# 1/sd applied in the rotations, and the maxima, weight splits and LN1 halves put in another order, in a two-layer transformer block on 8 cores

## The chip, the cores and the metric

The kernel runs as one program on all 8 cores of one Trainium2 chip; cores 0 to 3 are one die, cores 4 to 7 the other. Each core has five engines that run their own instruction streams and wait for each other by semaphores: TensorE (PE, matrix products; its weight loads are PEld), VectorE (DVE), ScalarE (ACT), GpSimd (POOL) and SyncE (SP), which here only starts DMA transfers. On-chip data lie in SBUF; products land in PSUM, in 8 banks of 128 partitions by 512 fp32 numbers. The metric is the device time in microseconds of the slowest core.

## The reference, cut to what matters

```
x = x + LN(attention(LN(x)))                       # x: 2 x 512 x 512, fp32
x = x + LN(ffn(LN(x)))
LN(x) = (x - mean) / sqrt(var + 1e-5)

attention: q = x Wq^T (32 heads of 16), k, v = x Wk^T, x Wv^T (8 heads of 16, each for 4 query heads)
           q, k rotated: x cos + rotate_half(x) sin
           softmax(causal(q k^T / 4)) v, then Wo^T
ffn:       gate, up = (x/128) Wg^T, (x/128) Wu^T    # 512 -> 1376
           inter = trunc(clip(silu(gate) * up * 128, -128, 127)) as int8
           trunc(clip(inter Wd^T * 128, -128, 127)) as int8
```

## The kernel before, in words

Four cores share one of the two batch entries. Each core computes K and V for all 512 positions of its entry and the queries of its own 128 positions (every fourth one), so that no core needs another. The four blocks of 128 positions are x[:, t, :], t = 0 to 3; "own" is a second copy of the core's own rows, for the residual.

Stage 1, first normalisation (LN0). For every block VectorE takes bn_stats and bn_aggr (mv holds mean and variance), ScalarE takes the root (`root(t)`, sd), VectorE inverts it (`inverse(t)`) and writes (x - mean)/sd back into x (`normed`). The order on VectorE is written out by hand: the statistics of block 2 stand ahead of the inverse of block 1. TensorE transposes each block (`transpose_x`, line 740) after some products on zeros (`keep_warm`, WARM_LOAD, line 788), and ScalarE copies it out (`copy_xT`).

Stage 2, projections and rotations. TensorE makes K (k_projection), Q in two halves and V (line 745). VectorE rotates K and Q in four calls `rope(u)`, with cos and sin in the tile tab. To keep fp32 accuracy in single-pass products, every number is split in a high part (fp32r) and a rest: ScalarE writes high parts (`high_stacked`), GpSimd the rests of K (k_stacked), VectorE those of Q (`low_stacked`). TensorE transposes these stacks (L772, L740) and ScalarE and VectorE copy the results to kT and qT.

Stage 3, attention, for 4 pairs j of KV heads. It runs by the list ATTENTION on TensorE and the list SCALAR on ScalarE:
- ("M", u): scores with the queries on the partitions, only to find each row's maximum. Six units for each pair (PU = 6, NU = 3 for each of the two heads e): query block 3 (512 keys), block 2 (384 keys), and blocks 1 and 0 together as two products of 256 keys (L840), each closed by a causal mask product (L847). VectorE reduces them (L601, L604, L605) and three PSUM banks go round, so that unit u waits for the reading of unit u-3.
- ("T", j): TensorE turns the eight maxima of a pair (L937), ScalarE copies them into four rows of qT (L439), so that the score product subtracts them itself.
- ("S", j, i): scores with the keys on the partitions (L869) and mask (L875), and ("E", j, i): ScalarE's Exp of it (L445). "SM" interleaves a score unit of pair j with a maximum unit that lies five ahead (LEAD).
- ("V", half, kb): probabilities times V (L886), ("O", half): ScalarE copies that sum (pv_sb, L450), TensorE turns it (L740), VectorE divides by the row sums (rden, o_nat, L636 and L640). ("OT", half): turned back (L896), copied to oT by ScalarE (L430; one half of the second by VectorE, L644). ("W", half, cols): product with Wo (L908).

Between the Exps ScalarE writes the high parts of the gate and up weights (`high`, L382, pieces gu00 to gu33, first digit the column chunk, second the 128 rows); the list BETWEEN says after which Exp. GpSimd takes the rests of chunks 0 and 1 (L351), VectorE of chunks 2 and 3 and of Wd (`low`, `split_wd`, L624, L628).

Stage 4: LN1 of the attention output by halves of 256 columns (L651, away L660, x2n L666), products on zeros meanwhile (WARM_NORM), transposes of x2n, high part x2h on ScalarE (L463) and rest x2l on VectorE (L671). Stage 5: gate and up in four column chunks, each with three passes of four products (x2h by high weights, x2h by rests, x2l by high weights, L979), SiLU, integer truncation on VectorE into q_int (L706), transposes of q_int (L740), products with Wd (L992), last LN and store.

All loads are started by SyncE at the program's start, in the order of the listing; only Wd waits for stage 2.

## Time and profile before

| | us |
|---|---|
| time, median of 3 runs | 95.82 (95.81 to 95.83) |
| the profiled execution | 96.31 |
| its span on the slowest core, core 7 | 94.2 |
| its spans on cores 0 to 6 | 93.1, 93.7, 93.3, 93.5, 93.6, 93.7, 93.6 |
| mean granted clock, cores 0 to 7 | 0.983, 0.975, 0.984, 0.986, 0.972, 0.983, 0.989, 0.956 |

On core 7 the busy shares are PE 86%, PEld 67%, DVE 74%, ACT 53%, POOL 32%. The page's slices (2.36 us each):

```profile
PE   4992999999999997979996978997999999997300
DVE  4647805699796996978999924799979999470790
ACT  5002525285896599995789665883802222262310
PEclk9999759999999999999999999999999999999955
DMA  1979999999999999991000000000000000000003
```

Each digit is the busy share of one slice in tenths, for PEclk the clock that TensorE was granted. TensorE is busy nearly throughout. The DMA engines work without a break for the first 18 slices and then stand still until the store. The chain that ended last is 63% PE, 13% ACT, 11% DVE and 7% DMA.

### The profile page before, as it was taken

Reading aid. Unit: us, or ns where it says so; the run is one execution under the profiler, and the core shown is the slowest. Engines: PE = TensorE matmul, PEld = TensorE weight load, DVE = VectorE, ACT = ScalarE, POOL = GpSimd, SP = SyncE. Lnnn points to the kernel's source line nnn. Section 1 sums busy time; section 2 is a strip of 40 time slices with the busy share of each in tenths; the row PEclk is TensorE's granted clock in tenths of the full one; section 3 lists DMA queues with packets and bytes.
Section 4 is the critical chain, followed back from the end, with each engine's and each line's share of the span. In section 5 each row is a group of like instructions: output and inputs, shape, how many; then the busy total and the mean of one; then the engine's idle time right before and its main releaser. Section 6 shows DMA issues by size and latency. Waiting matters only on the chain.

```text
span 94.2 us, 1506 instructions; the slowest of 8 cores (93.1 to 94.2 us)
## 1 busy us (share of the span) xinstructions
PE 80.7 (86%) x540; PEld 63.0 (67%) x540; DVE 69.3 (74%) x173; ACT 50.1 (53%) x90; POOL 30.1 (32%) x45
## 2 busy tenths in 40 slices
PE   4992999999999997979996978997999999997300
PEld 1350899999887775753563456643999999996200
DVE  4647805699796996978999924799979999470790
ACT  5002525285896599995789665883802222262310
POOL 7950095364017739696694000000000000000000
PEclk9999759999999999999999999999999999999955
DMA  1979999999999999991000000000000000000003
GB/s 23 184 231 354 286 307 329 325 349 329 309 327 321 320 383 319 325 323 51 0 0 0 0 0 0 7 0 0 0 0 0 7 0 0 0 0 0 0 3 111
DMA packets 2599, 13.02 MB, mean 138 GB/s; under 512 B 288, under 2 KB 800, under 8 KB 1696
## 3 DMA queue, kind: packets, MB, share of 16 engines
q1 hardware_dynamic: 2448, 12.80, 43.7%
q10 hardware_dynamic: 144, 0.13, 0.4%
q8 instruction: 4, 0.07, 0.3%
q14 instruction: 3, 0.02, 0.1%
HBM read 12.66 MB, written 0.26 MB: 137 GB/s over the span
## 4 chain that ended last, share of the span: by engine, by line
PE 63%; ACT 13%; DVE 11%; DMA 7%; issue 2%; SPq 1%; DVEq 0%; ACTq 0%
PE ps L979 16%; PE ps L745 13%; DMA x<-x 7%; PE ps L740 6%; PE ps L992 6%; PE ps L886 5%; ACT probs L445 5%; PE ps L869 4%; PE ps L840 4%; ACT guh L382 3%; PE ps L908 2%; ACT qT L439 2%; PE ps L772 2%; DVE stats L651 2%; PE ps L896 1%
## 5 line engine op out<-in xcount | busy, mean ns | idle before, releaser
L351 POOL TENSOR_TENSOR gul<-gu_raw,guh 128x256 fp32r<-128x256 f32 x24 | 19.6, 845 | 11.7 <-ACT guh L382 11.7
L445 ACT ACTIVATE probs<-ps 128x384 f32<-128x384 f32 (+1 forms) x24 | 11.9, 529 | 3.0 <-PE ps L875 2.8
L869 PE MATMUL ps<-qT,kT 128*128 128x256 f32 (+2 forms) x32 | 10.9, 392 | 1.1 <-ACT qT L439 1.1
L788 PE MATMUL ps<-warm 128*128 128x512 bf16 x33 | 9.1, 426 | 1.3 <-POOL warm L318 1.3
L601 DVE TENSOR_REDUCE mx<-ps 128x1 f32<-128x512 f32 (+1 forms) x16 | 9.3, 618 | 0.9 <-PE ps L847 0.9
L840 PE MATMUL ps<-kT,qT 128*128 128x256 f32 (+2 forms) x32 | 9.4, 354 | 0.0
L869 PEld LDWEIGHTS ps<-qT,kT 128*128 128x128 f32 x32 | 5.4, 190 | 4.6 <-ACT qT L439 1.6
L624 DVE TENSOR_TENSOR wdl<-wd_raw,wdh 128x1536 fp32r<-128x1536 f32 (+1 forms) x4 | 7.3, 1829 | 0.1
L382 ACT ACTIVATE guh<-gu_raw 128x768 fp32r<-128x768 f32 x8 | 6.7, 842 | 0.7 <-DMA gu_raw<-gu 0.7
L788 PEld LDWEIGHTS ps<-warm 128*128 128x128 bf16 x33 | 3.5, 108 | 5.4 <-issue 1.7
L359 ACT ACTIVATE sd<-mv,epsc 128x1 f32<-128x1 f32 x7 | 2.0, 292 | 9.1 <-DVE mv L513 9.1
L886 PE MATMUL ps<-probs,vone 128*32 128x512 f32 (+3 forms) x64 | 5.8, 444 | 0.6 <-ACT probs L445 0.6
L979 PE MATMUL ps<-gul,x2h 128*128 128x384 f32 (+2 forms) x32 | 6.3, 319 | 0.0
L480 ACT ACTIVATE f_y<-ps,gate_scale 128x384 f32<-128x384 f32 (+2 forms) x4 | 2.2, 551 | 7.4 <-PE ps L979 7.3
L992 PE MATMUL ps<-wdh,qT 128*128 128x256 f32 (+1 forms) x22 | 5.7, 295 | 0.5 <-ACT qT L471 0.5
L840 PEld LDWEIGHTS ps<-kT,qT 128*128 128x128 f32 x32 | 5.8, 191 | 0.3
L624 DVE TENSOR_TENSOR gul<-gu_raw,guh_late 128x704 fp32r<-128x704 f32 (+1 forms) x8 | 5.9, 783 | 0.0
L875 PE MATMUL ps<-identb,maskb 128*128 128x128 bf16 (+1 forms) x24 | 5.9, 247 | 0.0
L847 PE MATMUL ps<-maskb,identb 128*128 128x128 bf16 (+1 forms) x24 | 5.8, 242 | 0.0
L339 POOL MEMSET kT<- 4x2048 f32 (+1 forms) x2 | 3.6, 1796 | 5.7 <-DVE x L520 5.6
L992 PE MATMUL ps<-wdl,qT 128*128 128x256 f32 (+1 forms) x22 | 5.4, 282 | 0.0
L745 PE MATMUL ps<-wk,xT 128*128 128x128 f32 x32 | 5.3, 327 | 0.0
(108 smaller groups left out, 187.8 us busy)
## 6 DMA issues: line engine op xcount, KB each, us to landing
gu_raw<-gu SPq DMA_DIRECT2D x2, 1536.0 KB, 16.1
wd_raw<-wd SPq DMA_DIRECT2D x1, 2816.0 KB, 15.4
gu_raw<-gu SPq DMA_DIRECT2D x1, 1408.0 KB, 25.0
x<-x SPq DMA_DIRECT2D x4, 256.0 KB, 5.6
wq<-wq SPq DMA_DIRECT2D x1, 1024.0 KB, 9.3
wo_raw<-wo SPq DMA_DIRECT2D x1, 1024.0 KB, 20.9
gu_raw<-gu SPq DMA_DIRECT2D x1, 1024.0 KB, 27.7
wk<-wk SPq DMA_DIRECT2D x1, 256.0 KB, 6.6
```

The costliest lines, as they stand in the source:

```text
L351: ins = pool.tensor_tensor(lo[:, cols], raw[:, cols], hi[:, cols], ALU.subtract)
L382: act.activation(hi, raw, ACT.Copy).then_inc(w_hi[name], 1)
L445: act.activation(probs[half][:, 2 * pair + e, o:end], ps[:, S_BANK[n % len(S_BANK)], 0:end - o], ACT.Exp, scale=float(SCALE)).then_inc(exp ...
L601: dve.tensor_reduce(m[:, qb, e:e + 1], src[:, 0:(qb + 1) * P], AX.X, ALU.max, negate=True).then_inc(max_read, 1)
L624: dve.tensor_tensor(lo, raw, hi, ALU.subtract).then_inc(w_lo[name], 1)
L745: ins = pe.matmul(where, lhs(k), w[:, k, cols], start=(k == 0), stop=(k == KD - 1))
L788: pe.matmul(bank(WARM_BANK), warm[:, 0:P], warm[:, :], start=True, stop=True)
L840: pe.matmul(ps[:, k, o:o + n], qT[:, j, qb * P:(qb + 1) * P], kT[:, j, e, 0:n], start=(i == 0), stop=False, skip_group_check=True)
L869: pe.matmul(dst, kT[:, j, e, kb * P:(kb + 1) * P], src, start=(kb < TB - 1), stop=False, skip_group_check=True)
L886: ins = pe.matmul(ps[2 * HD * i:2 * HD * (i + 1), PV_BANK, kb * P:S], vone[:, kb, g, :], probs_of(half, kb)[:, i, :], start=(kb == 0), sto ...
L979: ins = pe.matmul(ps[:, GU_BANK[c % 2][which], 0:CHUNKS[c]], a[:, k, :], gu_at(w, c, k, which), start=(n == 0 and k == 0), stop=(n == 2 an ...
L992: ins = pe.matmul(ps[:, DN_BANK[half], 0:D // 2], qT2[0:m, i, :], w[0:m, i, WIDE[half]], start=(i == 0 and w is wdh), stop=(i == NBLK - 1 ...
```

## The change

Nine edits, in the order of the program:
1. SyncE starts wk ahead of x's block 2, and own ahead of wq instead of behind the first gate and up chunk.
2. VectorE only subtracts the mean (`centred_block`), right behind each block's bn_aggr. 1/sd is taken once for all four blocks (first_rstd) and multiplied into the cos and sin tables of K (`scaled_tables`); for Q the same with own's statistics, which are now taken between the first two rotations instead of behind the maxima; V gets it as ScalarE's scale, in four copies of 128 columns instead of one of 512. ScalarE's roots and copies alternate. WARM_LOAD has 3 products instead of 4 ahead of block 1.
3. Gate high pieces on ScalarE: gu00 moves behind the copies of qT of pairs 0 and 1; gu02, gu03 and gu10 stand ahead of the first Exp; two pieces stand no more between the Exps of pairs 0 and 1.
4. TensorE makes V of block 1 ahead of the transposes of q's first two stacks.
5. Maxima: per pair both heads' block 3, both heads' block 2, then block 1 of both heads in one product (512 columns) and block 0 of both in one (256), each with one reduction: 6 instead of 8 products and 6 instead of 8 reductions.
6. ("O", 1) stands ahead of ("W", 0, 0), and VectorE instead of ScalarE copies oT of the first half.
7. LN1: away and x2n of the first half, then those of the second.
8. The gate and up products run in the order of the list PRODUCTS (pass, 128 rows).
9. q_int is bf16 and is turned by ordinary products with the bf16 identity.

```diff
-NU = 3
-PU = 2 * NU
+PU = 6
...
-WARM_LOAD, WARM_WO, WARM_NORM = (17, 4, 0, 0), 2, 10
...
+WARM_LOAD, WARM_WO, WARM_NORM = (17, 3, 0, 0), 2, 10
+
+PRODUCTS = [(0, 0), (0, 1), (1, 0), (1, 1), (0, 2), (0, 3), (1, 2), (1, 3), (2, 0), (2, 1), (2, 2), (2, 3)]
...
-ATTENTION += [("V", 1, 1), ("V", 1, 2), ("OT", 0), ("V", 1, 3), ("W", 0, 0), ("O", 1), ("W", 0, 1)]
+ATTENTION += [("V", 1, 1), ("V", 1, 2), ("OT", 0), ("V", 1, 3), ("O", 1), ("W", 0, 0), ("W", 0, 1)]
...
-BETWEEN = {(0, 1): "gu03", (0, 3): "gu10", (1, 1): "gu11", (1, 3): "gu12", (2, 1): "gu13", (3, 0): "gu20", (3, 1): "gu21"}
+BETWEEN = {(0, 1): "gu11", (1, 1): "gu12", (2, 1): "gu13", (3, 0): "gu20", (3, 1): "gu21"}
...
-SCALAR += [("OT", 0), ("O", 1)]
+SCALAR += [("O", 1)]
...
-        q_int, e = place("q_int", [P, F], F32, a_probs)
+        q_int, e = place("q_int", [P, F], BF16, a_probs)
...
+        def max_unit(i):
+
+            return ((i % 2,), TB - 1 - i // 2) if i < 4 else ((0, 1), 5 - i)
...
             sp.dma_start(x[:, 1, :], x_in[1]).then_inc(x_loaded[1], 16)
+            sp.dma_start(wk[:, :, :], wk_in).then_inc(wk_loaded, 16)
             sp.dma_start(x[:, 2, :], x_in[2]).then_inc(x_loaded[2], 16)
-            sp.dma_start(wk[:, :, :], wk_in).then_inc(wk_loaded, 16)
...
             sp.dma_start(tab[:, 0:T_EYE], tables[:, 0:T_EYE]).then_inc(tab_loaded, 16)
+            sp.dma_start(own[:, :], own_in).then_inc(own_loaded, 16)
...
                 cols = slice(2 * KD * CH0[c], 2 * KD * (CH0[c] + CHUNKS[c]))
                 sp.dma_start(gu_raw[:, cols], gu_in[:, cols]).then_inc(w_loaded[f"gu{c}"], 16)
-                if c == 0:
-                    sp.dma_start(own[:, :], own_in).then_inc(own_loaded, 16)
...
-            for t in range(TB - 1):
+            for t in range(TB):
                 root(t)
-            copy_xT(0)
-            root(TB - 1)
...
             high_stacked(0)
+            root(OWN)
             high_stacked(1)
-            high("gu00")
             high_stacked(2)
...
             copy_qT(1)
+            high("gu00")
             act.preload_act_table(ACT.Exp)
             high("gu01")
+            high("gu02")
             copy_qT(2)
+            high("gu03")
             act.wait_ge(v_psum, 1)
-            act.activation(vone[:, :, :, 0:HD], bank(V_BANK).rearrange("p (t g d) -> p t g d", t=TB, d=HD),
-                           ACT.Copy).then_inc(v_copied, 1)
+            act.wait_ge(first_rstd, 1)
+            for t in range(TB):
+                act.activation(vone[:, t, :, 0:HD], ps[:, V_BANK, t * P:(t + 1) * P].rearrange("p (g d) -> p g d", d=HD),
+                               ACT.Copy, scale=rstd[:, t:t + 1]).then_inc(v_copied, 1)
             copy_qT(3)
-            high("gu02")
-
-            def copy_oT(half, parts):
-                act.wait_ge(ot_psum, half + 1)
-                for part in parts:
-                    dst, src = oT_parts(half, part)
-                    act.activation(dst, src, ACT.Copy).then_inc(ot_copied[half], 1)
+            high("gu10")
+
+            def copy_oT():
+                act.wait_ge(ot_psum, 2)
+                dst, src = oT_parts(1, 0)
+                act.activation(dst, src, ACT.Copy).then_inc(ot_copied[1], 1)

...
-                elif step[0] == "OT":
-                    copy_oT(0, (0, 1))

             for name in GU_LATE[LATE_ALONG:KD]:
                 high(name)
-            copy_oT(1, (0,))
+            copy_oT()
...
+            def centred_block(t):
+                dve.wait_ge(var_ready, t + 1)
+                dve.tensor_scalar(x[:, t, :], x[:, t, :], mv[:, t, 0:1], None, ALU.subtract).then_inc(xn_ready, 1)
+
+            def scaled_tables(cols, shape, factor, signal, after):
+
+                t = tab[:, cols].rearrange("p (a t d) -> p a t d", a=2, d=HD)
+                dve.wait_ge(tab_loaded, 16)
+                dve.wait_ge(signal, after)
+                link(dve.tensor_tensor(t, t, factor.unsqueeze(1).unsqueeze(3).broadcast_to(shape), ALU.mult))
...

             zeroed = step(dve.memset(kT[SLOT:P, :, 0, :].bitcast(F32), 0.0))
-            s0 = load_stats(0)
-            aggregate(0, 1, s0)
-            i0 = inverse(0)
-            normed(0, i0)
-            s1 = load_stats(1)
-            aggregate(1, 1, s1)
-            s2 = load_stats(2)
-            i1 = inverse(1)
-            aggregate(2, 1, s2)
-            normed(1, i1)
-            s3 = load_stats(3)
-            i2 = inverse(2)
-            aggregate(3, 1, s3)
-            normed(2, i2)
-            i3 = inverse(3)
-            normed(3, i3)
+            for t in range(TB):
+                aggregate(t, 1, load_stats(t))
+                centred_block(t)
+            dve.wait_ge(sd_ready, TB)
+            dve.reciprocal(rstd[:, 0:TB], sd[:, 0:TB]).then_inc(first_rstd, 1)
+            scaled_tables(slice(T_COSK, T_COSQ), [P, 2, TB, HD], rstd[:, 0:TB], first_rstd, 1)
             rope(0)
+            dve.wait_ge(own_loaded, 16)
+            aggregate(OWN, 1, step(dve.bn_stats(stats[:, OWN, 0, :], own[:, :])))
             rope(1)
+            scaled_tables(slice(T_COSQ, T_EYE), [P, 2, 1, HD], rstd[:, OWN:OWN + 1], dve_step, inverse(OWN))
             rope(2)
             copy_kT(0)
             rope(3)
...
                     dve.wait_ge(max_psum, u + 1)
-                    if kind < 2:
-                        qb = TB - 1 - kind
-                        dve.tensor_reduce(m[:, qb, e:e + 1], src[:, 0:(qb + 1) * P], AX.X, ALU.max,
-                                          negate=True).then_inc(max_read, 1)
-                    else:
-                        dve.tensor_reduce(m[:, 1, e:e + 1], src[:, 0:2 * P], AX.X, ALU.max, negate=True)
-                        dve.tensor_reduce(m[:, 0, e:e + 1], src[:, 2 * P:3 * P], AX.X, ALU.max,
-                                          negate=True).then_inc(max_read, 1)
+                    dve.tensor_reduce(mx[j][:, qb, heads[0]:heads[-1] + 1], bank(max_bank(u))[:, 0:(qb + 1) * P * len(heads)].rearrange(
+                        "p (e n) -> p e n", e=len(heads)), AX.X, ALU.max, negate=True).then_inc(max_read, 1)
...
-            dve.wait_ge(own_loaded, 16)
-            aggregate(OWN, 1, step(dve.bn_stats(stats[:, OWN, 0, :], own[:, :])))
...
             for half in range(2):
                 for name in (("wd0", "wd1"), ("gu20", "gu21"))[half]:
                     (low if half else split_wd)(name)
+                if half:
+                    copy_oT(0, 0)
+                    copy_oT(0, 1)
...
-            dve.wait_ge(ot_psum, 2)
-            dst, src = oT_parts(1, 1)
-            dve.tensor_copy(dst, src).then_inc(ot_copied[1], 1)
+            copy_oT(1, 1)
...
-            for cols, a in zip(WIDE, attn):
+            for i, (cols, a) in enumerate(zip(WIDE, attn)):
                 shifted = step(dve.tensor_scalar(away[:, cols], a, mv[:, LN1, 0:1], None, ALU.subtract))
-            inverted = inverse(LN1)
-            dve.wait_ge(dve_step, centred)
-            dve.wait_ge(dve_step, shifted)
-            dve.wait_ge(dve_step, inverted)
-            for cols in WIDE:
+                if i == 0:
+                    inverted = inverse(LN1)
+                    dve.wait_ge(dve_step, centred)
+                dve.wait_ge(dve_step, max(shifted, inverted))
...
             v_projection(0)
+            v_projection(1)
             q_stacked_transposes(0)
-            v_projection(1)
             q_stacked_transposes(1)
...
-                g, kind, k = u // NU, u % NU, max_bank(u)
-                j, e = g // 2, g % 2
-                for i, qb in enumerate((TB - 1 - kind,) if kind < 2 else (1, 0)):
-                    n, o = max(qb + 1, 2) * P, i * 2 * P
-                    pe.matmul(ps[:, k, o:o + n], qT[:, j, qb * P:(qb + 1) * P], kT[:, j, e, 0:n],
-                              start=(i == 0), stop=False, skip_group_check=True)
+                j, i = divmod(u, PU)
+                heads, qb = max_unit(i)
+                n = qb + 1
+                pe.matmul(blocks(max_bank(u), n * len(heads)).rearrange("p (e k) q -> p e k q", k=n),
+                          qT[:, j, qb * P:(qb + 1) * P],
+                          kT[:, j, heads[0]:heads[-1] + 1, 0:n * P].rearrange("p e (k q) -> p e k q", q=P),
+                          start=True, stop=False, skip_group_check=True)
...
+                heads, qb = max_unit(u % PU)
+                pe.matmul(blocks(max_bank(u), TB)[:, qb:(qb + 1) * len(heads):qb + 1, :], identb[:, 0, :],
+                          maskb[:, 0:len(heads), :], start=False, stop=True, skip_group_check=True).then_inc(max_psum, 1)
...
-                    for n, (a, w, ready) in enumerate(((x2h, 1, x2_hi), (x2h, 2, x2_hi), (x2l, 1, x2_lo))):
-                        for k in range(KD):
...
+                    passes = ((x2h, 1, x2_hi), (x2h, 2, x2_hi), (x2l, 1, x2_lo))
+                    for i, (n, k) in enumerate(PRODUCTS):
+                        a, w, ready = passes[n]
...
-                transposes(QT2_BANK[c % 2], [q_int[:, o:o + n] for o, n, cc in BLOCKS if cc == c], qt2_psum)
+                for i, (o, n, _) in enumerate([b for b in BLOCKS if b[2] == c]):
+                    ins = pe.matmul(ps[0:n, QT2_BANK[c % 2], i * P:(i + 1) * P], q_int[:, o:o + n], identb[:, 0, :],
+                                    start=(i == 0), stop=True, skip_group_check=True)
+                ins.then_inc(qt2_psum, 1)
```

ScalarE, from the last copy of kT to the second pair's maxima, before. The names: kT and qT are the turned K and Q, guh the high gate and up parts, vone V with its column of ones, probs the Exps; `L439 ... 4x512` is ("T", j).

```order
L396 ACTIVATE qT<-ps 128x512 x2
L417 ACT_TABLE_LOAD
L382 ACTIVATE guh<-gu_raw 128x768
L396 ACTIVATE qT<-ps 128x512
L421 ACTIVATE vone<-ps 128x32x16
L396 ACTIVATE qT<-ps 128x512
L382 ACTIVATE guh<-gu_raw 128x768
L439 ACTIVATE qT<-ps 4x512
L445 ACTIVATE probs_58<-ps 128x512 x2
L382 ACTIVATE guh<-gu_raw 128x768
L445 ACTIVATE probs_58<-ps 128x384 x2
L382 ACTIVATE guh<-gu_raw 128x768
```

The same place after the change (the line numbers are those of the changed kernel):

```order
L400 ACTIVATE qT<-ps 128x512 x2
L386 ACTIVATE guh<-gu_raw 128x768
L419 ACT_TABLE_LOAD
L386 ACTIVATE guh<-gu_raw 128x768 x2
L400 ACTIVATE qT<-ps 128x512
L386 ACTIVATE guh<-gu_raw 128x768
L427 ACTIVATE vone<-ps,rstd 128x8x16 x4
L400 ACTIVATE qT<-ps 128x512
L386 ACTIVATE guh<-gu_raw 128x768
L444 ACTIVATE qT<-ps 4x512
L450 ACTIVATE probs_58<-ps 128x512 x2
L386 ACTIVATE guh<-gu_raw 128x768
```

Ahead of the first ("T", 0) there are now five high pieces instead of two, and V in four copies; between the Exps of a pair there is one piece instead of two.

TensorE at the end of attention, before, from the last V products of the second half to the products with the second half of Wo. oT_67 and oT_68 are the two halves' oT, pv_sb_91 the second half's sum:

```order
L886 MATMUL ps<-probs_69,vone 32x256 x4
L896 MATMUL ps<-tab,o_nat_92 128x128 x4
L886 MATMUL ps<-probs_69,vone 32x128 x4
L908 MATMUL ps<-wo_raw,oT_67 128x256 x2
L740 MATMUL ps<-tab,pv_sb_91 128x128 x4
L908 MATMUL ps<-wo_raw,oT_67 128x256 x2
L896 MATMUL ps<-tab,o_nat_93 128x128 x4
L788 MATMUL ps<-warm 128x512 x2
```

And after the change:

```order
L878 MATMUL ps<-probs_69,vone 32x256 x4
L888 MATMUL ps<-tab,o_nat_92 128x128 x4
L878 MATMUL ps<-probs_69,vone 32x128 x4
L734 MATMUL ps<-tab,pv_sb_91 128x128 x4
L900 MATMUL ps<-wo_raw,oT_67 128x256 x4
L888 MATMUL ps<-tab,o_nat_93 128x128 x4
L782 MATMUL ps<-warm 128x512 x2
```

The transposes of pv_sb of the second half now stand ahead of both products with oT of the first half.

## Rows read from the trace of the kernel before

**Rows 1.** Spans and mean granted clock of two cores.

```profile
core 5: 93.7 us, clock 0.983
core 7: 94.2 us, clock 0.956
```

**Rows 2.** TensorE's timeline, core 7: start, length, instruction [idle time before it, releaser].

```profile
9.66 0.66 PE L740 MATMUL ps<-tab,x 128*128 128x128 f32 x4 [1.90 <-DVE x L520]
...
16.35 2.14 PE L745 MATMUL ps<-wq,xT 128*128 128x256 f32 x8
```

**Rows 3.** Core 7, stretch: length, busy PE PEld DVE ACT POOL, PEclk, DMA, GB/s.

```profile
10.80:14.20 3.40, 3.40 (x19) 3.40 (x18) 0.73 (x4) 1.03 (x2) 2.56 (x2) 0.50 0.98 299
```

**Rows 4.** TensorE's timeline, core 5, first stages.

```profile
6.90 0.60 PE L740 MATMUL ps<-tab,x 128*128 128x128 f32 x4
...
9.41 0.66 PE L740 MATMUL ps<-tab,x 128*128 128x128 f32 x4 [1.05 <-DVE x L520]
...
11.27 0.66 PE L740 MATMUL ps<-tab,x 128*128 128x128 f32 x4 [0.26 <-DVE x L520]
...
14.94 2.13 PE L745 MATMUL ps<-wq,xT 128*128 128x256 f32 x8
```

**Rows 5.** TensorE's timeline, core 0.

```profile
9.40 0.66 PE L740 MATMUL ps<-tab,x 128*128 128x128 f32 x4 [1.37 <-DVE x L520]
```

**Rows 6.** VectorE's timeline, core 5, first stages.

```profile
5.96 0.69 DVE L524 BATCH_NORM_STATS2 stats<-x 128x6 f32<-128x512 f32 x1
...
8.01 0.69 DVE L524 BATCH_NORM_STATS2 stats<-x 128x6 f32<-128x512 f32 x1 [1.14 <-DMA x<-x]
...
8.84 0.52 DVE L520 TENSOR_SCALAR x<-x,mv,rstd 128x512 f32<-128x512 f32 x1
9.88 0.69 DVE L524 BATCH_NORM_STATS2 stats<-x 128x6 f32<-128x512 f32 x1 [0.52 <-DMA x<-x]
```

**Rows 7.** ScalarE's timeline, core 5, second stage and attention.

```profile
19.63 0.84 ACT L382 ACTIVATE guh<-gu_raw 128x768 fp32r<-128x768 f32 x1 [2.25 <-DMA gu_raw<-gu]
...
23.33 0.59 ACT L396 ACTIVATE qT<-ps 128x512 fp32r<-128x512 f32 x1
...
30.52 0.59 ACT L439 ACTIVATE qT<-ps 4x512 fp32r<-4x512 f32 x1
...
34.74 0.85 ACT L382 ACTIVATE guh<-gu_raw 128x768 fp32r<-128x768 f32 x1
```

**Rows 8.** TensorE's timeline, core 5, first pair of attention.

```profile
31.21 0.47 PE L869 MATMUL ps<-qT,kT 128*128 128x512 f32 x1
...
35.46 0.22 PE L847 MATMUL ps<-maskb,identb 128*128 128x128 bf16 x1
36.26 0.50 PE L869 MATMUL ps<-qT,kT 128*128 128x512 f32 x1 [0.58 <-ACT qT L439]
```

**Rows 9.** TensorE's timeline, core 5, end of attention.

```profile
54.25 0.43 PE L886 MATMUL ps<-probs,vone 128*32 128x128 f32 x8
55.19 1.13 PE L908 MATMUL ps<-wo_raw,oT 128*128 128x256 f32 x4 [0.51 <-ACT oT L430]
56.16 0.60 PE L740 MATMUL ps<-tab,pv_sb 128*128 128x128 f32 x4
...
57.99 0.63 PE L896 MATMUL ps<-tab,o_nat 128*128 128x128 f32 x4 [0.36 <-DVE o_nat L640]
```

**Rows 10.** ScalarE's groups by shape, core 7: count, busy us, mean ns.

```profile
L463 ACT ACTIVATE x2h<-ps 128x256 fp32r<-128x256 f32 x2 | 0.8, 384 | 1.5 <-PE ps L740 1.5
...
L480 ACT ACTIVATE f_y<-ps,gate_scale 128x256 f32<-128x256 f32 x1 | 0.5, 475 | 2.4 <-PE ps L979 2.4
```

**Rows 11.** VectorE's timeline, core 5, Wd split and LN1.

```profile
44.86 0.96 DVE L628 CAST wdh<-wd_raw 128x1536 fp32r<-128x1536 f32 x1
...
62.15 0.88 DVE L660 TENSOR_SCALAR away<-ps,mv 128x256 f32<-128x256 f32 x2
...
63.23 0.88 DVE L666 SCALAR_TENSOR_TENSOR x2n<-away,rstd,own 128x256 f32<-128x256 f32 x2
```

**Rows 12.** Core 5, stretch (columns as in rows 3).

```profile
43.00:43.50 0.50, 0.50 (x6) 0.27 (x2) 0.47 (x3) 0.00 (x0) 0.33 (x1) 1.00 0.17 45
```

**Rows 13.** The chain that ended last, core 5: start, length, what.

```profile
31.03 0.07 PE ps L847
...
73.41 0.33 PE ps L740 x3
```

## What the change does to the time, told before it was run

> **What bounds the kernel now.** I read the spans of all cores first, then the chain of waits, then the timelines by engine. The slowest core of the profiled execution, core 7, spans 94.2 us, and the execution took 96.31, so 2.1 us lie around the span. 95.82, the median, less 2.1 is 93.7: the span of core 5 [rows 1], not of core 7. What sets core 7 apart is one place. Its TensorE stood idle for 1.90 us ahead of the transposes of block 1, and from 10.8 to 14.2 us it was granted 0.50, the lower of its two levels, 1.2 GHz [rows 2, 3]. From those transposes to the first product with wq it took 16.35 - 9.66 = 6.7 us; core 5 took 14.94 - 9.41 = 5.5, its waits included [rows 2, 4]. Idle times of 1.37 us (core 0) and 1.05 us (core 5) were not followed by the low clock [rows 4, 5]. So I work on core 5, and come back to the clock among the rivals.
>
> On core 5 the chain has five parts; the reader is to see a different limit in each. To about 15 us the blocks of x arrive and are normalised; block 1 was there at 5.96, but its own normalisation stood in VectorE's queue behind the statistics of block 2, which waited for a DMA until 8.01, and so ran at 8.84 [rows 6]. Then ScalarE waited 2.25 us, to 19.63, for gate weights that no one needed yet (high piece gu00), with the high part of q behind it [rows 7]. In attention, TensorE runs a pair of heads without a gap and then waits 0.58 us for ScalarE's copy of the next maxima, which stands behind a high piece [rows 7, 8]. At the end of attention TensorE and ScalarE hand work to each other [rows 9]. From the gate products on TensorE alone sets the time.
>
> **Part 1, the first normalisation.** Nothing waits for a root now before a block is turned. Block 1's chain is statistics 0.69, aggregate (estimated at 0.2 from the gap between rows) and the subtraction (0.52 for the form with two scalars): 5.96 + 1.4 = 7.4. TensorE turns block 0 at 6.90, runs three products on zeros, and can turn block 1 at about 8.0 instead of 9.41. Then it is the DMA that is late: wk takes block 2's place in the queue (8.0), block 2 comes one 256 KB transfer later (I take 8.95, halfway between 8.01 and 9.88 [rows 6]), block 3 as before, 9.88. Block 2 is turned at 8.95 + 1.4 = 10.3, block 3 at 11.7, and the first product with wq comes at 14.0 instead of 14.94 [rows 4]: 0.9 us earlier. Bounds: 0 (own, 256 KB, now stands ahead of wq, and wq may land that late) and 1.4 (all of block 1's lead). The new scaling of the tables (two small products, two inverses) fits in VectorE's gaps; if not, it costs 0.3 at the first rotation.
>
> **Part 2, from the projections to the first Exp.** From the first product with wq the chain of products and transposes takes to ScalarE's first copy of qT 23.33 - 14.94 = 8.4 us on core 5, with ScalarE's wait for gu00 in it [rows 4, 7]. Without that wait only TensorE's own work is left, 8.1 (its idle time ahead of q's transposes, 0.8, goes, but V of block 1, 0.9, now stands ahead of them, and GpSimd's zeroing still holds K's rests back by about 0.2). So that copy starts at 22.1, 1.2 earlier.
> After it ScalarE becomes the limit. Before, it was 30.52 - 23.33 = 7.2 us from there to the copy of the first maxima [rows 7], of which 1.4 were waits for TensorE. Those waits vanish, three copies now run back to back and overlap by 0.1 each, three high pieces are added at 0.75 (a piece of 0.84 overlaps its neighbours by 0.1), and V takes four copies of 128 columns with a scale by a tile. That form is not in the trace: a copy of 256 columns is 384 ns, a SiLU of 256 columns with such a scale 475 ns [rows 10]. Without any charge for the scale and 0.11 less for half the columns it is 0.27, with the charge and no less for the columns 0.475; less 0.1 of overlap I take 0.26 each, 1.05 for four against 0.5: +0.55 (bounds +0.2 and +1.0). Sum: 7.2 - 1.4 - 0.3 + 2.25 + 0.55 = 8.3. The copy of the maxima starts at 22.1 + 8.3 = 30.4 instead of 30.52, and the first score product at 31.05 instead of 31.21 [rows 8]: -0.15. All that the first 23 us gained is spent here. The Trainium skill (ScalarE: Activation LUTs, What ACT_TABLE_LOAD costs) gives an ACTIVATE 186 ns plus 0.833 ns a column, 93 ns more for each pointer operand, and 93 ns of overlap; by it the four copies take 1.17 us, an estimate, and the first score product comes 0.1 later. The rows agree: 475 - 384 = 91 ns.
>
> **Part 3, the pairs.** TensorE needs, from the first score product of pair 0 to the last mask, 35.53 - 31.21 = 4.3 us and waits until 36.26 [rows 8], because high piece gu10 at 34.74 stands ahead of the copy on ScalarE [rows 7]. Without the piece ScalarE could copy at 34.8 and TensorE is the limit. Of its work, 256 columns of 1,024 in the small maximum products go, about 0.1 us. So pair 0 takes 4.25 instead of 5.05: -0.8. Pair 1 has the same pattern (one row of the pattern stands for both; the two waits are the only ones on that copy): -0.73. Pairs 2 and 3 have one maximum unit left: -0.1. VectorE reads a pair's maxima in about 3.6 us instead of 4.0, so it does not become the limit; if it did, it would cost at most that difference.
> VectorE comes to the split of Wd 0.9 earlier through own's statistics and 1.7 through the above, near 42.5 instead of 44.86 [rows 11]. Wd has then just landed: from 43.0 to 43.5 the DMA share is 0.17 [rows 12], so it waits about 0.5 us and the results are still a microsecond ahead of TensorE's need.
>
> **Part 4, the end of attention.** Before: V's last product ends near 54.65, Wo's first at 55.19, the transposes of pv_sb at 56.16, Wo again, then o_nat's transposes at 57.99 after a wait of 0.36 [rows 9]. Now pv_sb is copied at once (0.60 and two handovers, to 55.35 in old time), transposed to 55.8, and both products with Wo (0.96 each) end at 57.7. VectorE has 1.9 us for o_nat under them, where it needs 1.1, and its two copies of oT (0.43 each) lie under pv_sb's copy. -0.27, bounds -0.36 and +0.3 (the copies of oT behind the rests gu20 and gu21 late).
>
> **Part 5, LN1.** away of the first half (0.44), the inverse, x2n: the first half is there 0.2 earlier, the second, 63.23 + 0.88 before [rows 11], 0.3 later. The gate products wait for both, and save a stop of 0.14 since four of them now need only the first half of x2h. -0.1, bounds +0.2 and -0.3.
>
> **Part 6, the rows of q_int.** A group of three fp32 transposes takes 0.33 on the chain, 0.11 each; a bf16 mask product of 128 columns 0.07 [rows 13]. There are 11, all on TensorE's path: 11 x 0.037 = -0.4. The bounds are 0 and -0.55 (half of 0.11). The Trainium skill (TensorE: Matmul & The Clock Gate, Back-to-back issue gap) has about 81 ns for each pair of load and product of 128 columns in a stream; by it the sum would be -0.3, an estimate.
>
> **The sum.** -0.15 - 0.8 - 0.73 - 0.1 - 0.27 - 0.1 - 0.4 = -2.55. Core 5's span goes from 93.7 to 91.15, and with 2.1 around it the time is 93.3. Against the profiled execution's 96.31 this is -3.0, of which 0.5 is core 7's clock and no work of the change.
>
> **Rivals.**
> A. The loads set the early stage. wk ahead of block 2 and own ahead of wq delay just what TensorE then waits for. For it: the DMA engines have no free moment there, and block 2 was waited for 1.14 us [rows 6]. Against it: block 3 and everything behind own move by one transfer at most. The 1.2 us of part 2 are lost: 93.3 + 1.2 = 94.5.
> B. One fall of the clock. ScalarE's new queue leaves TensorE idle ahead of the first score product: it has some 6.7 us of work in ScalarE's 8.9, so about 1.5 us of idle time in a stretch that has small waits too. In the rows 1.37 us had no effect and 1.90 us had [rows 2, 5]. 3.4 us at half clock in a stretch that TensorE bounds lose 1.7: 95.0.
> C. Slower: the clock falls twice, also after block 1, where TensorE stands 0.3 and 0.9 us. From core 7, that costs 6.7 - 5.3 = 1.4 more [rows 2, 4], and with ScalarE's queue starting later nothing absorbs it: 93.3 + 1.7 + 1.4 = 96.4. It decides from the point at which both pauses come near 1.9 us. Against it: seven of eight cores kept 1.00 before.
> D. The pairs do not get shorter, since Exp copies or maxima take the wait's place. For it: ScalarE has 4.1 us of work in a pair of 4.25. Then 1.5 is lost: 94.8.
>
> **How the numbers follow.** The forecast, 92.5 to 93.9, has 0.52; A 0.18; B 0.17; D 0.07; C 0.04, and 0.02 that the gains cancel in small pieces. The range is 92.4 to 95.2: its lower end adds the unused bounds of parts 1, 4 and 6, its upper end takes in A, B and D. What this measurement can tell from no change is about 0.2%, 0.2 us. Faster by over 0.2%: 0.92; within 0.2%: 0.03; slower: 0.05.
>
> **What would show it.** Block 1 turned near 8.0 and the first wq product near 14. ScalarE without a wait from the first copy of qT to the first maxima, 8.3 us, and TensorE idle 1.5 us ahead of the first score product at a granted clock of 1.00. Pairs 0 and 1 at 4.25 us with no wait for the copy of the maxima. TensorE dense from pv_sb's transposes to o_nat's. Groups of three q_int transposes at 0.22 us. The forecast is wrong if the first score product is later than 32, or if PEclk shows 0.50 there.

## The result, and the profile after

The changed kernel takes 94.82 us (median of four, 94.39 to 94.92) against 95.81 of the kernel before, timed beside it: ratio 0.9897, 95% interval 0.9862 to 0.9932. That is 1.0 us faster. The forecast was 93.3, a gain of 2.5; the time lies inside the range, and the gain is less than half of the one told. Times and ratios here and below are those of executions in the usual, fast state; single executions of any kernel fall into a slower one and are left out.

The work did get shorter by about what was forecast. The places of core 5 stand against those of before [rows 4, 8, 9]. TensorE's timeline of the changed kernel, core 5 (start, length, instruction [idle time before it, releaser]):

```profile
7.76 0.60 PE L734 MATMUL ps<-tab,x 128*128 128x128 f32 x4
8.84 0.60 PE L734 MATMUL ps<-tab,x 128*128 128x128 f32 x4
...
13.80 2.24 PE L739 MATMUL ps<-wq,xT 128*128 128x256 f32 x8
...
29.28 0.61 PE L929 MATMUL ps<-tab,ms 128*36 128x128 f32 x4 [0.81 <-DVE ms L605]
...
31.20 0.50 PE L861 MATMUL ps<-qT,kT 128*128 128x512 f32 x1
...
35.33 0.49 PE L861 MATMUL ps<-qT,kT 128*128 128x512 f32 x1
...
39.46 0.50 PE L861 MATMUL ps<-qT,kT 128*128 128x512 f32 x1
...
53.58 0.63 PE L734 MATMUL ps<-tab,pv_sb 128*128 128x128 f32 x4 [0.81 <-ACT pv_sb L455]
54.05 1.89 PE L900 MATMUL ps<-wo_raw,oT 128*128 128x256 f32 x8
55.77 0.60 PE L888 MATMUL ps<-tab,o_nat 128*128 128x128 f32 x4
...
62.42 0.60 PE L972 MATMUL ps<-guh,x2h 128*128 128x384 f32 x2
```

The pairs start at 31.20, 35.33 and 39.46, with no wait for ScalarE's copy of the maxima in between. The comparison also needs three rows of the kernel before, from TensorE's timeline of core 5 (the first score product of pair 2, the first gate product) and VectorE's (the last products with own):

```profile
41.24 0.50 PE L869 MATMUL ps<-qT,kT 128*128 128x512 f32 x1 [0.57 <-ACT qT L439]
...
64.77 0.98 PE L979 MATMUL ps<-guh,x2h 128*128 128x384 f32 x4 [0.17 <-ACT x2h L463]
...
90.52 0.88 DVE L730 SCALAR_TENSOR_TENSOR own<-away,rstd,own 128x256 f32<-128x256 f32 x2
```

And the end of the changed kernel on core 5, VectorE's timeline:

```profile
87.02 0.61 DVE L719 TENSOR_SCALAR away<-last_q,mv 128x256 f32<-128x256 int8 x2
87.55 0.16 DVE L520 RECIPROCAL rstd<-sd 128x1 f32<-128x1 f32 x1
87.74 0.88 DVE L724 SCALAR_TENSOR_TENSOR own<-away,rstd,own 128x256 f32<-128x256 f32 x2
```

| stretch on core 5 | before | after | change | forecast |
|---|---|---|---|---|
| to the first score product | 31.21 | 31.20 | 0.0 | -0.15 |
| pairs 0 and 1 | 10.03 | 8.26 | -1.77 | -1.53 |
| to the first gate product | 23.53 | 22.96 | -0.57 | -0.47 |
| to the start of the last products with own | 25.75 | 25.32 | -0.43 | -0.4 |
| from there to the span's end | 3.2 | 4.1 | +0.9 | 0 |

Down to the start of the last arithmetic the core is 2.78 us earlier (2.55 forecast). Then 0.9 is given back where nothing computes: in the store of the output. On the slowest core of the changed kernel, core 6, it is more. SyncE's and ScalarE's queues in the timeline (issues of the two halves of out), and from the view of the DMAs how long each took from issue to landing (the last number):

```profile
88.58 0.35 SPq L316 DMA_DIRECT2D out<-own  x1
...
88.98 0.37 ACTq L495 DMA_DIRECT2D out<-own  x1
...
out<-own SPq DMA_DIRECT2D x1, 128.0 KB, 1.8
out<-own ACTq DMA_DIRECT2D x1, 128.0 KB, 3.5
```

Both halves are 128 KB. In the kernel before, ScalarE's half landed in 1.8 to 1.9 us on all eight cores; now in 2.7 to 3.5, while SyncE's still takes 1.7 to 1.8.

What lies in the 1.7 us between 1.8 and 3.5 shows in the view of the DMAs cut to 90.2 to 91.8 us, core 6 (40 slices of 0.04 us; q10 is ScalarE's queue of the store, q14 a queue of program code). The view books each packet, with all its time and bytes, in the slice in which it starts:

```profile
DMA  6639000000000000000000000000000000000000
GB/s 205 205 103 256 0 0 0 0 0 0 0 0 0 0 0 0 0 0 0 0 0 0 0 0 0 0 0 0 0 0 0 0 0 26 0 0 0 0 0 0
...
q10 hardware_dynamic: 39, 0.02, 4.8%
q14 instruction: 1, 0.01, 4.6%
```

By 90.4 all of the store but its last 1 KB has started. That last packet (26 GB/s in one slice) starts at 91.52, 1.1 us later. The code packet is the large one in the fourth slice (256 GB/s): it starts at about 90.34, and its 4.6% of 16 engines over 1.6 us is 1.18 us on one engine, so it ends at 91.52, just where the last packet of the store starts. Elsewhere such a packet of 8 KB with no other transfer beside it takes 0.3 to 0.5. On core 7, where it is short, the same view from 90.0 to 92.0 us (slices of 0.05 us) has:

```profile
GB/s 41 0 0 164 0 0 0 0 0 20 0 0 0 0 0 0 0 0 0 0 0 0 0 0 0 0 0 0 0 0 0 0 0 0 0 0 0 0 0 0
...
q14 instruction: 1, 0.01, 1.0%
```

The code packet starts at 90.17, takes 0.3 us, and the store's last packet starts at 90.47, again right behind it. The same holds on all eight cores: a last packet of the store starts within 0.02 us of the code packet's end. Part of the delay lies behind that: the span ends 1.3 us behind the store's last packet (mean of the eight cores), and 0.8 behind it in the kernel before. So on core 7 the packet takes no longer than elsewhere, and the half still lands in 2.8 us instead of 1.8. What those 0.5 us are stays open.

The same view of the kernel before, core 5, 91.0 to 92.0 us:

```profile
DMA  0000009000000000000000000000000001249689
GB/s 0 0 0 0 0 0 328 0 0 0 0 0 0 0 0 0 0 0 0 0 0 0 0 0 0 0 0 0 0 0 0 0 0 41 82 164 328 246 287 328
...
q14 instruction: 1, 0.01, 2.8%
```

There the code packet (328 GB/s in one slice, at 91.15) took 2.8% of 16 engines over 1.0 us, 0.45 us, and was done before the store's first data at 91.8. So it was there before too, in a gap. What had moved it was the question.

### The profile page after: what moved, and what is told of

It reads as the page before. It is cut to its first block, busy times and chain, and to the rows that moved or that the text cites. A ratio compares the mean times of both kernels' runs of the same rounds, so it can differ in the third digit from the quotient of the medians.

```text
span 92.9 us, 1483 instructions; the slowest of 8 cores (91.1 to 92.9 us)
## 1 busy us (share of the span) xinstructions
PE 78.1 (84%) x530; PEld 59.5 (64%) x531; DVE 70.6 (76%) x167; ACT 49.6 (53%) x92; POOL 28.1 (30%) x45
## 4 chain that ended last, share of the span: by engine, by line
PE 60%; ACT 18%; DVE 7%; DMA 6%; issue 2%; SPq 1%; DVEq 0%; ACTq 0%
PE ps L972 16%; PE ps L739 10%; DMA x<-x 6%; PE ps L988 6%; PE ps L861 6%; PE ps L878 6%; ACT guh L386 4%; PE ps L734 3%; ACT guh_late L386 3%; PE ps L831 3%; ACT qT L400 2%; PE ps L766 2%; ACT probs L450 2%; PE ps L900 2%; PE ps L867 2%
## 5 line engine op out<-in xcount | busy, mean ns | idle before, releaser
L355 POOL TENSOR_TENSOR gul<-gu_raw,guh 128x256 fp32r<-128x256 f32 x24 | 17.4, 768 | 11.6 <-ACT guh L386 11.6
L596 DVE TENSOR_REDUCE mx<-ps 128x1 f32<-128x512 f32 (+3 forms) x24 | 13.3, 593 | 2.3 <-PE ps L839 2.0
L831 PE MATMUL ps<-kT,qT 128*128 128x512 f32 (+2 forms) x24 | 9.0, 396 | 0.3 <-ACT qT L400 0.2
L972 PE MATMUL ps<-gul,x2h 128*128 128x384 f32 (+2 forms) x32 | 7.6, 319 | 0.0
L617 DVE CAST wdh<-wd_raw 128x1536 fp32r<-128x1536 f32 (+1 forms) x4 | 4.1, 1030 | 2.4 <-DMA wd_raw<-wd 2.4
L972 PEld LDWEIGHTS ps<-gul,x2h 128*128 128x128 f32 x32 | 5.5, 189 | 0.0
```

Source lines behind the costliest of these rows:

```text
L355: ins = pool.tensor_tensor(lo[:, cols], raw[:, cols], hi[:, cols], ALU.subtract)
L596: dve.tensor_reduce(mx[j][:, qb, heads[0]:heads[-1] + 1], bank(max_bank(u))[:, 0:(qb + 1) * P * len(heads)].rearrange("p (e n) -> p e n", ...
L831: pe.matmul(blocks(max_bank(u), n * len(heads)).rearrange("p (e k) q -> p e k q", k=n), qT[:, j, qb * P:(qb + 1) * P], kT[:, j, heads[0]:h ...
L972: ins = pe.matmul(ps[:, GU_BANK[c % 2][which], 0:CHUNKS[c]], a[:, k, :], gu_at(w, c, k, which), start=(i == 0), stop=(i == len(PRODUCTS) - 1))
```

## The experiments

In each run, the time is against the kernel before, timed beside it (95.67 to 95.81). Three means are used below: the mean over the eight cores of a profiled execution of the start of the first score product, of the span, and of a stretch; each is worked out from the eight cores' traces.

| run | us | ratio to before | 95% interval |
|---|---|---|---|
| changed kernel | 94.82 | 0.9897 | 0.9862 to 0.9932 |
| e1, VectorE's program 12 longer | 94.06 | 0.9814 | 0.9774 to 0.9854 |
| e2, ScalarE's program 12 longer | 94.79 | 0.9907 | 0.9875 to 0.9940 |
| e3, both halves stored by SyncE | 95.00 | 0.9914 | 0.9895 to 0.9933 |
| e4, bf16 rows alone | 95.29 | 0.9970 | 0.9940 to 0.9999 |
| e5, VectorE's program 17 longer | 93.60 | 0.9781 | 0.9757 to 0.9804 |
| e6, before, VectorE's program 3 shorter | 97.03 | 1.0149 | 1.0121 to 1.0178 |
| e7, e5 with the high pieces back | 94.78 | 0.9900 | 0.9879 to 0.9920 |
| e8, e5 with wk behind block 2 | 93.26 | 0.9750 | 0.9729 to 0.9772 |
| e9, e8 with Wo's order back | 93.85 | 0.9792 | 0.9756 to 0.9828 |
| e10, e8 with LN1 as before | 93.01 | 0.9709 | 0.9677 to 0.9741 |
| e11, high pieces alone | 95.26 | 0.9941 | 0.9911 to 0.9970 |

**e1 and e2: whose code is it?** Counting what the programs issue, VectorE has 193 instructions before and 190 after, ScalarE 111 and 114. Of the waits in the padding two make one instruction. The padding does nothing but wait for what is long there:

```diff
+            for _ in range(24):
+                dve.wait_ge(warm_ready, 1)
             zeroed = step(dve.memset(kT[SLOT:P, :, 0, :].bitcast(F32), 0.0))
```

e2 has the same loop in front of ScalarE's `act.wait_ge(eps_ready, 1)`.

> The changed kernel, with 24 waits that are already met put at the start of VectorE's program (12 more instructions there, in its idle time before x arrives). Theory T (the changed kernel's ScalarE store lands 0.9 to 1.6 us late because an 8 KB fetch of program code now falls among the store's last packets, and the code is VectorE's, which has three instructions fewer than before): the fetch goes ahead of the store, out<-own by ScalarE lands in 1.8 to 1.9 us again on every core instead of 2.7 to 3.5, from the start of the last own product to the span's end it is 3.15 us instead of 3.9 to 4.8, and the time is 93.4 to 93.9. Rival U (the code is ScalarE's): nothing changes, 94.8. Rival V (the late landing is no fetch, but the store's own doing or the queue's): 94.8.

> The changed kernel, with 24 met waits (12 more instructions) at the start of ScalarE's program instead. Theory T (VectorE's code): the landing stays at 2.7 to 3.5 us, 94.8. Rival U (ScalarE's code): 1.8 to 1.9 us, 93.4 to 93.9. Rival V: 94.8.

e1 takes 94.06, e2 94.79. In e1 ScalarE's half lands in 1.8 to 1.9 us on all eight cores again; in e2 it stays at 2.7 to 3.5. On core 6 of e1 the view of the DMAs from 86 to 88 us has the code packet, at 86.75, and the view of the whole span the landing:

```profile
q14 instruction: 1, 0.01, 1.3%
...
out<-own ACTq DMA_DIRECT2D x1, 128.0 KB, 1.9
```

The code is VectorE's. From the end of the last product with own to the span's end it is 2.25 us in e1 (mean of eight cores), 3.43 in e2, 3.40 in the changed kernel, 2.27 before. That is 1.15 us, but the time fell by only 0.76. The rest is in VectorE's timeline of e1, core 6, last normalisation:

```profile
85.26 0.42 DVE L715 SCALAR_TENSOR_TENSOR last_q<-last_sign,last_cut 128x256 int8<-128x256 f32 x1
86.09 0.43 DVE L715 SCALAR_TENSOR_TENSOR last_q<-last_sign,last_cut 128x256 int8<-128x256 f32 x1 [0.41 <-ACT last_sign L492]
```

The second product stands 0.41 us idle. The view names ScalarE's sign as releaser, but that ended at 85.62, before the standstill began at 85.68: the releaser named is the last event there was, not the cause. In the changed kernel the two run back to back, 0.04 apart. The code packet starts 0.66 us behind this standstill (86.75). All eight cores of e1 have the 0.41, and no core of any other run has it there. The reading is that there are two prices for one event, the crossing into the next piece of code: 0.37 us in which the engine does nothing, and a packet that someone else's DMA may have to wait for. That both belong to one event is argued from their order in e1; e5 tests whether the first moves with the count of instructions.

**e3: the store by another queue.** Both halves are issued by SyncE, the second behind a wait for `out_ready`, 2.

> The changed kernel, but SyncE issues both halves of the output, the second 0.4 us behind the first, and ScalarE none. Theory T: the fetch still falls about 1.75 us after the first issue, among the second half's last packets, and the second half lands late, 2.5 us or more; the time is 94.5 to 95.0. Rival V (it is ScalarE's queue that lands late): 1.8 us for both, 93.5 to 94.0.

95.00, by its ratio the same as the changed kernel within the intervals. Its view of the DMAs gives the two halves together: on cores 0 to 3 their middle is 2.4 to 2.8 us, where two halves in time would give 1.8. ScalarE's queue is not what lands late; whoever stores the last half meets the packet. Rival V falls.

**e5: the crossing moved further.** The loop runs to 34 instead of 24.

> The changed kernel with 34 met waits at the start of VectorE's program (17 more instructions). In e1, with 12 more, VectorE stood still for 0.41 us ahead of its second product with the sign in the last normalisation, where 0.04 was usual; the fetch began 0.67 us later; both moved with the count of instructions. Theory T (a crossing from one block of VectorE's code to the next costs it about 0.4 us of standstill and then fetches 8 KB): with 17 more the crossing falls into VectorE's wait of 2.5 us for the last down products, the standstill is hidden, the fetch is over before the store, and the time is 93.7 (0.37 less than e1). Rival: the 0.41 us belongs to that instruction and stays: 94.05, as e1.

93.60. VectorE's timeline, core 6, the same place:

```profile
84.47 0.90 DVE L709 TENSOR_SCALAR last_cut<-ps 128x256 int32<-128x256 int32 x2 [2.56 <-PE ps L990]
85.42 0.89 DVE L715 SCALAR_TENSOR_TENSOR last_q<-last_sign,last_cut 128x256 int8<-128x256 f32 x2
```

The idle 0.41 is gone, the code packet starts at 81.5, and ScalarE's half of the store lands in 1.8 to 2.0. Against e1 this is 0.46 us less, 0.3 by the ratios, about the 0.37 of the standstill. But the crossing is not seen to fall into the wait of 2.56 us: that begins at 81.91, 0.4 us behind the packet's start, and from 80.09 to 81.91 VectorE works without a gap. So the price of the standstill moves with the count of instructions, as expected; where it went is not seen, and the 0.66 us between standstill and packet of e1 do not hold here.

**e6: the kernel before, with less to do.** Four waits of VectorE that others contain are left out:

```diff
                 dve.wait_ge(kt_psum, phase + 1)
-                dve.wait_ge(pads_ready, 8)
...
-            dve.wait_ge(dve_step, centred)
-            dve.wait_ge(dve_step, shifted)
             dve.wait_ge(dve_step, inverted)
```

> The kernel before, with four waits of VectorE left out that other waits already contain (two for pads_ready, two of three ahead of x2n): three instructions fewer, 190 as in the changed kernel, and no work removed. Theory T: the crossing moves from the last own product to behind the program's end, the fetch falls among the store's last packets, out<-own by ScalarE lands in 2.7 to 3.5 us instead of 1.8 to 1.9, 0.1 us of standstill goes, and the time is 96.5 to 96.9, slower than before by 0.7 to 1.1. Rival (the late landing comes from something else in the change): 95.7 to 95.8.

97.03: 1.4 us slower than the kernel before, by three instructions fewer (the four waits make three). ScalarE's half lands in 2.6 to 4.0 us on the eight cores. It is the plainest of the runs, since no arithmetic, load or order differs. From its DMA view, core 5:

```profile
out<-own SPq DMA_DIRECT2D x1, 128.0 KB, 1.9
out<-own ACTq DMA_DIRECT2D x1, 128.0 KB, 4.0
```

The price is even above what was expected (0.7 to 1.1): ScalarE's half takes up to 4.0 us where the changed kernel had up to 3.5.

**e4: the bf16 rows alone.** The edit is the change's `q_int` in bf16 and its product with `identb`.

> The kernel before, with one part of the change alone: q_int in bf16 and its transposes as products with the bf16 identity (the only part that acts after the gate products). VectorE's count of instructions is that of before. Prediction's part 6: -0.4, 95.4. From the changed kernel's rows (0.18 for a group of three instead of 0.33): four groups, -0.15 each: -0.6, 95.2. The landing of the store stays at 1.8 to 1.9 us.

95.29, between the two forecasts. From the first gate product to TensorE's last product it is 21.9 us against 22.3 before (means of eight cores, start to start): 0.4, as part 6 said; the interval of the time's ratio allows 0 to 0.6.

**e7 and e11: the high pieces.** e7 puts them back in e5; e11 moves them alone, in the kernel before.

```diff
-BETWEEN = {(0, 1): "gu11", (1, 1): "gu12", (2, 1): "gu13", (3, 0): "gu20", (3, 1): "gu21"}
+BETWEEN = {(0, 1): "gu03", (0, 3): "gu10", (1, 1): "gu11", (1, 3): "gu12", (2, 1): "gu13", (3, 0): "gu20", (3, 1): "gu21"}
...
-            high("gu03")
...
-            high("gu10")
```

> e5 with ScalarE's high pieces gu03, gu10, gu11 and gu12 back where the kernel before has them in the pairs (two fewer ahead of the first Exp). By the prediction's parts 2 and 3 ScalarE's queue sets both stretches: the first score product 1.5 us earlier, near 30.0, the pairs 0 and 1 longer by 0.8 and 0.73, waits of 0.5 to 0.6 for the copy of the maxima back, and the time within 0.3 of e5 (93.7). Rival (TensorE or VectorE sets the first score product, so that the pieces ahead of it were free): the first score product less than 0.5 earlier, 94.7 to 95.2. Rival D (pairs no longer with the pieces in them): 92.2 to 92.5.

> The kernel before with ScalarE's high pieces placed as in the changed kernel (gu03 and gu10 ahead of the first Exp, gu11 and gu12 one place each in pairs 0 and 1) and no other edit. If the pieces are the large part of the gain also without the rest, the pairs 0 and 1 shorten by 1.2 to 1.5 together and the first score product comes 0.5 later: 94.7 to 95.1. Rival (before, two more pieces ahead of the first Exp cost their full 1.5, since ScalarE's queue set it there, and only the earlier start of the changed kernel makes room): 95.5 to 95.9.

e7 takes 94.78, 1.2 more than e5: the rival that was named for e7, not the prediction's arithmetic. TensorE's timeline of e7, core 5, the first score products of pairs 1 and 2:

```profile
35.22 0.50 PE L861 MATMUL ps<-qT,kT 128*128 128x512 f32 x1 [0.56 <-ACT qT L442]
...
40.09 0.50 PE L861 MATMUL ps<-qT,kT 128*128 128x512 f32 x1 [0.56 <-ACT qT L442]
```

The two waits are back, and the second pair takes 4.87 us instead of 4.13, the first about as much. The first score product comes only 0.5 us earlier without two pieces of 0.75 ahead of it (30.80 against 31.32, means). So with gu03 and gu10 out of the way something else is the limit 0.5 us earlier, and two thirds of the 1.5 us in front were free. e11 says the same of the kernel before: first score product 31.12 where e4 and e6, without the moved pieces, have 30.66 and 30.82; the two pairs 8.8 us instead of 10.0 (core 5). Both are as expected, but the time, 95.26, lies between the two forecasts (94.7 to 95.1, and 95.5 to 95.9); by its ratio e11 is 0.6 faster than before.

**e8: wk behind block 2.**

> e5 with wk's load back behind that of block 2. By the prediction's part 1 block 2 comes one transfer earlier and wk one later, so K of block 0 waits for wk with block 2's transposes behind it: first product with wq up to 0.5 later, 93.9 to 94.2. Rival A (the loads behind them set the early stage, whatever the order): 93.7.

93.26, 0.3 faster than e5, where 0 or slower was expected (the intervals of the two ratios overlap a little). In e5 block 2 comes late on core 5, in e8 it does not. TensorE's timeline of e5, core 5, the transposes of blocks 2 and 3:

```profile
10.11 0.66 PE L736 MATMUL ps<-tab,x 128*128 128x128 f32 x4 [0.41 <-DVE x L528]
...
11.50 0.62 PE L736 MATMUL ps<-tab,x 128*128 128x128 f32 x4
```

and of e8:

```profile
9.97 0.60 PE L736 MATMUL ps<-tab,x 128*128 128x128 f32 x4
...
11.30 0.60 PE L736 MATMUL ps<-tab,x 128*128 128x128 f32 x4
```

TensorE did wait for wk once, 0.6 us on core 0 of e8, but not on cores 2, 5 and 7; on the whole the first score product is 0.3 earlier (31.02 against 31.32, means). The other kernels agree: with wk ahead of block 2 the mean is 31.26 to 31.33 (changed kernel, e1, e2, e5), with wk behind it 30.96 to 31.19 (e8, e9, e10). Of the change's edits, this one cost time, 0.1 to 0.4 us.

**e9 and e10: the end of attention and LN1,** undone one at a time on e8.

```diff
-ATTENTION += [("V", 1, 1), ("V", 1, 2), ("OT", 0), ("V", 1, 3), ("O", 1), ("W", 0, 0), ("W", 0, 1)]
+ATTENTION += [("V", 1, 1), ("V", 1, 2), ("OT", 0), ("V", 1, 3), ("W", 0, 0), ("O", 1), ("W", 0, 1)]
```

> e8 with the transposes of the second half's pv_sb back between the two products with Wo's first half, as in the kernel before (ScalarE's and VectorE's parts stay). Prediction's part 4: the order gives 0.27 (bounds 0.36 and -0.3), so this is 93.5 against e8's 93.26. Rival (TensorE waits for the copies in either order): 93.2 to 93.3.

> e8 with both halves of away ahead of the inverse and x2n in LN1, as before. Prediction's part 5: 0.1 (bounds -0.2 and 0.3): 93.35. Rival: the first half earlier helps no one, since the gate products wait for the second: 93.2 to 93.3. VectorE has one instruction fewer, which leaves the crossing in its wait for the down products.

e9 takes 93.85, 0.6 more than e8 (0.4 by the ratios, whose intervals overlap). The traces are clearer: from the end of the last product with V to the first gate product it takes 10.35 us against 9.65 in e8 (means of eight cores), 0.7 more. TensorE's timeline, core 6, has the reason:

```profile
53.13 1.13 PE L902 MATMUL ps<-wo_raw,oT 128*128 128x256 f32 x4 [0.92 <-DVE oT L625]
54.09 0.60 PE L736 MATMUL ps<-tab,pv_sb 128*128 128x128 f32 x4
54.53 1.03 PE L902 MATMUL ps<-wo_raw,oT 128*128 128x256 f32 x4
55.93 0.63 PE L890 MATMUL ps<-tab,o_nat 128*128 128x128 f32 x4 [0.36 <-DVE o_nat L639]
```

With the copies of oT on VectorE, behind its rests of gu20 and gu21, the old order waits 0.92 where the kernel before waited 0.51 [rows 9]. So 0.4 to 0.7 is the worth of the order given that move, and not of part 4 as a whole.

e10 takes 93.01: at least as fast as e8 without the split of LN1. From the end of the products with Wo to the first gate product both need 3.54 us; from the first gate product to TensorE's last product it takes 21.85 instead of 21.96 us (means). The split of LN1 gained nothing. The new order of the gate products, the other half of part 5, is in e10 too, and no run takes it out alone.

e10 is the fastest kernel of the study, 2.7 us faster than the kernel before and 1.8 faster than the changed one, with all of the change's parts but two, and 17 instructions that do nothing.

## Why the prediction was wrong, point by point

**The step that failed** is one that the prediction did not work out but took over: "its span and 2.1 around it", with the stretch from the last arithmetic to the landing of the output as before. The sum has no term for this stretch, and gives no reason for leaving it out. It was treated as a constant, 3.2 us from the start of the last products with own to the end of core 5's span; it became 4.1 there and 4.8 on core 6. The cause is shown, by e1, e5 and e6: three instructions fewer on VectorE move a packet of its code from ahead of the store into the store's last packets. How the packet holds the store up is shown for a part only: the last packet of the store starts when the code packet ends, and the 0.5 us behind that stay open. No part of the forecast looked at how many instructions an engine's program has, and a change that merges maxima and inverses does change it. Worth 1.2 us, 94.82 against 93.60, or 1.1 by the ratios.

**The basis** was late by 0.3 to 0.5. Core 5's 93.7 was taken for the median since 93.7 + 2.1 is 95.8, and core 7's 94.2 was put down to its clock. But the whole profiled execution was late in its first stage: the first score product came at 31.15 in the mean over its cores, at 30.66 and 30.82 in e4 and e6, and the mean span was 93.6 against 93.16 in the executions timed later. The gain of 2.78 on core 5 contains this, as does the forecast's 2.55: a part of it was measured against a late early stage. e5, with the code packet out of the way, has 2.1 of the forecast's 2.5, and the missing 0.4 is about what the basis was late.

**Part 1.** Block 1 was turned at 8.84, not 8.0, because block 0 came at 7.76 instead of 6.90 on that core; from there TensorE ran dense on core 5 (on core 6 it waited 1.3 us ahead of block 2), and the first product with wq came at 13.80 (14.0 told). Right in its chain; wrong in holding that wk ahead of block 2 pays: e8 has 0.3 for the reverse. Against the usual early stage (first product with wq at 14.36 in e4 and 14.51 in e6, means, and 13.93 in the changed kernel) the gain is 0.4 to 0.6, not 0.9.

**Part 2.** Right on core 5 within 0.3. ScalarE's timeline of the changed kernel:

```profile
22.36 1.09 ACT L400 ACTIVATE qT<-ps 128x512 fp32r<-128x512 f32 x2 [0.19 <-PE ps L734]
...
28.18 1.13 ACT L427 ACTIVATE vone<-ps,rstd 128x128 f32<-128x128 f32 x4
...
30.56 0.59 ACT L444 ACTIVATE qT<-ps 4x512 fp32r<-4x512 f32 x1
```

First copy at 22.36 (22.1 told), 8.2 us from there to the maxima (8.3), the four copies of V 1.13 (1.05 told). The Trainium skill (ScalarE: Activation LUTs, What ACT_TABLE_LOAD costs) makes it 1.17, an estimate, which is nearer. The first score product came at 31.20 instead of 31.05. ScalarE's queue did set it, but it stood only 0.5 us above the next limit, which the prediction did not look for: of the 1.5 us of pieces that e7 takes out of the queue only 0.5 counted. And against the usual early stage the first score product is not 0.15 earlier but 0.5 later.

**Part 3.** Right, and somewhat under: each pair 4.13 (4.25 told). The split of Wd began at 42.69 (42.5 told) after a wait for its DMA of 1.18 (0.5 told); nobody waited for it.

**Part 4 and part 5.** Together -0.57 with pairs 2 and 3 on core 5 (-0.47 told). In the means of eight cores part 4, from the end of the last product with V to the end of Wo's products, takes 6.11 us instead of 6.45: -0.34, where -0.27 was told. From there to the first gate product it is 3.54 instead of 3.64, the -0.1 of part 5; but e10 has 3.54 as well, so the split of LN1 is not what gave it, and the split costs 0.1 in the gate products.

**Part 6.** -0.4 told, -0.43 on core 5, -0.4 in e4. In the chain of waits of the changed kernel, core 5, a group of three transposes shows

```profile
71.13 0.18 PE ps L981 x3
```

0.18 where 0.22 was told and 0.33 stood before [rows 13].

**The rivals.** A (94.5) and D (94.8) lie close to the time, but neither happened: the early stage was not held back by 1.2, and the pairs did get shorter. A time near a rival's number is no evidence for it. Of A's mechanism, loads that come late for TensorE, 0.3 us did happen (e8). B and C did not happen: TensorE stood 0.81 us ahead of the turning of the first maxima (L929, at 29.28), and nowhere 1.5 us ahead of the first score product, and the granted clock was 1.00 on all eight cores from 3 to 84 us.

## What the runs showed of the hardware

Behind the start, the trace lists packets of an instruction queue (q14) of 8 KB, three in a span, of which the last belongs to VectorE's code: it moved from between 89 and 91 us to about 87 and 81.5 when VectorE's program was made longer at its start (e1, e5), and stayed when ScalarE's was (e2). One of the other two, near 38 us, moved to 31 in e2, and so belongs to ScalarE. VectorE stood still for 0.37 us on every core of e1, 0.67 us before its packet; in e5 the packet comes without a standstill that can be seen. The Trainium skill (Runtime: NRT & Kernel Launch, Instruction fetch mechanics) calls the cost of a boundary "mostly hidden"; e1 measures a part that is not, and e5 agrees with the sentence.

Alone, the packet took 0.3 to 0.5 us; among the store's packets 0.3 to 1.2 on the eight cores of the changed kernel and 0.45 to 1.8 in e6, and in the changed kernel the last packet of the store came right behind it on every core. The Trainium skill (DMA: Bandwidth & Descriptors, Queues, rings and completion order) has each DMA engine take its queues in turn, a whole packet at a time; the last store packet at 91.52, right behind the code packet's 1.18 us, agrees. Why the code packet mostly takes longer there than alone was not settled.

## What to carry to other kernels

A forecast of an optimised kernel's last per cent has to include what stands behind its last instruction: compare the landing of the final store in the two traces first, before the reasons for the arithmetic. When an engine's instruction count changes by even a few, look where its packets of code fall, and move them away from the last arithmetic and the final store with instructions that do nothing; here that was worth 1.2 us, more than half of what the changed kernel gains with it. And take the basis of a sum from the mean of all cores in each stage, since one execution's early stage can be 0.4 us off the usual one, and compare it with a second execution where there is one.
